# Deformable convolution: the first image's x held whole in the gather ring, and its early stage reordered

**Trace summary.** One profiled execution on the slowest core, in us unless ns is written; L12 is line 12 of the kernel. 1 busy time (PEld: TensorE's weight loads), 2 busy tenths in 40 slices (PEclk: granted clock), 3 DMA queues, 4 the chain that ended last, 5 costly groups with the idle time before them and its releaser, 6 DMA issues.

```text
span 3927.4 us, 63754 instructions
## 1 busy us (share of the span) xinstructions
PE 3551.4 (90%) x14742; PEld 2228.5 (57%) x14742; DVE 3189.0 (81%) x8651; ACT 2249.3 (57%) x4286; POOL 2739.7 (70%) x2600
## 2 busy tenths in 40 slices
PE   8789999999999989999999999998999888888888
PEld 5456555655555555555555555555555555555555
DVE  3388888878888888888887888888878888888887
ACT  4356555555555556555555555555655555555555
POOL 0077777777777777777777777777777777777775
PEclk9899999999999999999999999999999999999999
DMA  6599999999999999999999999999999999999997
GB/s 206 182 398 410 411 400 410 394 392 409 388 403 399 383 410 395 387 411 396 398 396 389 409 392 396 405 381 410 398 388 410 409 406 404 389 387 410 390 410 310
DMA packets 457326, 1518.82 MB, mean 387 GB/s; under 512 B 49433, under 2 KB 75033, under 8 KB 456729
## 3 DMA queue, kind: packets, MB, share of 16 engines
q0 software_dynamic: 373248, 1359.12, 87.4%
q1 hardware_dynamic: 83764, 156.98, 11.3%
HBM read 1399.51 MB, written 115.62 MB: 386 GB/s over the span
## 4 chain that ended last, share of the span: by engine, by line
DMA 51%; issue 26%; POOL 8%; DVE 8%; PE 5%; ACT 1%; POOLq 1%; DVEq 0%; ACTq 0%; SPq 0%
DMA corners<-corner_table,idx_cur 50%; POOL corners L356 8%; DVE val L578 5%; DVE corners L569 2%; PE acc L731 2%; PE zo L687 1%; PE acc L687 1%; POOLq L354 1%; DMA corner_table<-trow 0%; PE vt L720 0%; ACT trow L372 0%; PE xt L687 0%; DVE trow L517 0%; ACT val L403 0%; PE xt L701 0%
## 5 line engine op out<-in xcount | busy, mean ns | idle before, releaser
L356 POOL DMA_INDIRECT corners<-corner_table,idx_cur x2592 | 2737.8, 1056 | 1156.1 <-issue 894.8
L731 PE MATMUL acc<-val_c,w_cko 128*128 128x384 f32 x6912 | 2438.6, 498 | 2.4 <-ACT val_c L410 2.4
L569 DVE SCALAR_TENSOR_TENSOR corners<-corners,wts_cur 128x512 f32<-128x512 f32 x2592 | 1933.9, 746 | 570.9 <-DMA corners<-corner_table,idx_cur 360.5
L403 ACT ACTIVATE val<-corners,wts_cur 128x256 f32<-128x256 f32 x2592 | 1264.1, 508 | 949.0 <-DVE corners L569 873.8
L731 PEld LDWEIGHTS acc<-val_c,w_cko 128*128 128x128 f32 x6912 | 1286.4, 196 | 738.0 <-issue 65.3
L578 DVE SCALAR_TENSOR_TENSOR val<-corners,wts_cur,val 128x256 f32<-128x256 f32 x2592 | 1237.9, 478 | 38.7 <-ACT val L403 38.5
L720 PE MATMUL vt<-ident,val 128*128 128x128 f32 x5184 | 836.6, 282 | 342.6 <-DVE val L578 338.2
L720 PEld LDWEIGHTS vt<-ident,val 128*128 128x128 f32 x5184 | 606.5, 142 | 697.7 <-DVE val L578 481.6
L410 ACT COPY val_c<-vt 128x768 f32<-128x768 f32 x864 | 689.8, 798 | 444.2 <-PE vt L720 442.3
L687 PE MATMUL zo<-xbuf,woff_c 128*96 128x384 f32 x576 | 218.4, 500 | 0.0
L584 DVE MEMSET breath<- 128x16 f32 x2592 | 186.6, 72 | 0.0
(11 more groups left out here) (66 smaller groups left out, 712.0 us busy)
## 6 DMA issues: line engine op xcount, KB each, us to landing
corner_table<-trow SPq DMA_DIRECT2D x48, 1536.0 KB, 15.4
corners<-corner_table,idx_cur POOLq DMA_INDIRECT x2592, 17.1
out<-out_sb SPq DMA_DIRECT2D x96, 384.0 KB, 11.0
xbuf<-in_x SPq DMA_DIRECT2D x80, 384.0 KB, 6.9
xbuf<-in_x SPq DMA_DIRECT2D x4, 864.0 KB, 10.4
xbuf<-in_x SPq DMA_DIRECT2D x4, 672.0 KB, 8.6
corners<-in_L_conv_w SPq DMA_DIRECT2D x2, 1152.0 KB, 7.5
corner_table<-zeros SPq DMA_DIRECT2D x8, 192.0 KB, 5.9
```

Source lines behind the costliest of these rows:

```text
L356: nc.gpsimd.indirect_dma_start(out=corners[:, slot, j, :], out_offset=None, in_=tables[m], in_offset=bass.IndirectOffsetOnAxis(ap=idx_cur[ ...
L403: nc.scalar.activation(val[s % 2][:, j, :], corners[:, slot, j, 0:C], ACT.Copy, scale=wts_cur[par][:, col:col + 1]).then_inc(product, 1)
L569: nc.vector.scalar_tensor_tensor(rows[:, :, 0, :], rows[:, :, 1, :], wts_cur[par][:, col:col + 1], rows[:, :, 0, :], ALU.mult, ALU.add).th ...
L731: mm = nc.tensor.matmul(acc[oh][:, 0:GPIX], w_cko[:, half * TAPS + tap, oh * P:(oh + 1) * P], val_c[s % 2][:, half, :], start=(tap == 0 an ...
```

**Timings so far.**

| | before |
|---|---|
| time, median of 3 runs | 3929.32 us (3927.54 to 3930.4) |
| profiled execution, own time | 3929.21 us |
| profiled execution, span | 3927.4 us |
| TensorE (PE) busy | 3551.4 us, 90% |
| VectorE (DVE) busy | 3189.0 us, 81% |
| GpSimd (POOL) busy | 2739.7 us, 70% |
| ScalarE (ACT) busy | 2249.3 us, 57% |
| bytes moved by DMA | 1518.82 MB, mean 387 GB/s |
| gathers' share of 16 DMA engines | 87.4% |

**Reference program.**

```python
om = _conv3x3(x, w_off) + b_off[None, :, None, None]
off_x = om[:, 0:K]
off_y = om[:, K:2 * K]
mask = jax.nn.sigmoid(om[:, 2 * K:3 * K])
...
sy = off_y + ky[None, :, None, None] + gy[None]
sx = off_x + kx[None, :, None, None] + gx[None]
val = jax.vmap(_bilinear_sample)(x, sy, sx)
val = val * mask[:, None]
out = jnp.einsum('nckhw,ock->nohw', val, w.reshape(COUT, CIN, K))
inv = gamma * jax.lax.rsqrt(var + EPS)
out = out * inv[None, :, None, None] + (beta - mean * inv)[None, :, None, None]
return jax.nn.relu(out)
```

**Modification.** All of image 0's x is loaded into the ring, which has exactly its size, in 12 transfers. Rows are turned from there, through five PSUM banks instead of two, and two blocks ahead of the convolution; the convolution reads the ring too, in 24 steps of four rows, and a group whose rows cross a block's border becomes two matmuls. The raw output weights are loaded into the row buffers `trow` after the last table write of image 0, and turned after the last convolution. The gathers of image 0 wait for its own padding and table writes, and for the first six slots also for the convolutions that still read them. The loops of image 0's stage A become straight-line code. Table writes are counted per row buffer, so two can be under way.

```diff
-        trow = [sb(f"trow{i}", [W, ROWS + 1, 2, C]) for i in range(2)]
+        trow_all = [sb(f"trow{i}", [P, ROWS + 1, 2, C]) for i in range(2)]
+        trow = [t[0:W, :, :, :] for t in trow_all]
...
-        zo_early = [zo, acc[0]]
-        xt_early = [xt[:, :, :], acc[1][:, :].rearrange("p (r c) -> p r c", r=2)]
+        z_first = [zo, acc[0]]
+        t_first = [v.rearrange("p (r c) -> p r c", r=2)
+                   for v in (acc[1][:, :], vt[0][:, 0, :], vt[0][:, 1, :], vt[1][:, 0, :])] + [xt[:, :, :]]
...
+        x_ring = corners[:, :, :, :].rearrange("p r t c -> p (r t c)")\
+            .rearrange("p (i h q) -> p i h q", i=BPI, h=HALVES)
...
-            def free_rows(n, i):
+            def free_rows(n, i, par):
 
                 a = i + n * BPI
-                if not first_of_all(n, i):
-                    sp.wait_ge(table_written, a * 16)
+                sp.wait_ge(table_written[1 - par], (a + par) * 8)
...
+            for i in range(3):
+                load_block(i)
...
+            for i in range(3, BPI):
+                load_block(i)
+            sp.wait_ge(filled, 1)
+            pad_table(0)
+            for i in range(BPI):
+                write_table(0, i, i % 2)
+                if i > 0:
+                    free_rows(0, i, i % 2)
             for h in range(HALVES):
                 sp.dma_start(w_raw[:, h], w[h * P:(h + 1) * P].rearrange("o c a b -> o c (a b)")).then_inc(loaded_w, 16)
...
-            pool.wait_ge(padded, 16 * 5 * N)
-            pool.wait_ge(w_turned, W_BANKS)
             for m in range(N):
-                pool.wait_ge(table_written, 16 * BPI * (m + 1))
+                pool.wait_ge(padded[m], 16 * 5)
+                for par in range(2):
+                    pool.wait_ge(table_written[par], 8 * BPI * (m + 1))
...
+                            if m == 0 and par == 0 and s < RING:
+                                pool.wait_ge(z_ready, min(2 * (2 * s + 3), 2 * BPI))
...
+            copy_first(0)
+            copy_first(1)
...
+            for q in range(2 * BPI):
+                shift_partials(q // 2, q % 2, z_first[q % 2])
+                if q >= 2 and q % 2 == 0:
+                    sigmoid(q // 2 - 1)
+                if q + 2 < BPI:
+                    copy_first(q + 2)
+            sigmoid(BPI - 1)
             for k in range(W_BANKS):
                 act.wait_ge(w_turned, k + 1)
...
+            for q in range(2 * BPI):
+                if q > 0:
+                    take_offsets((q - 1) // 2, (q - 1) % 2, z_first[(q - 1) % 2])
...
+                if q + 2 < BPI:
+                    all_differences(q + 2)
...
+            turn_first(0)
+            turn_first(1)
+            for q in range(2 * BPI):
+                pe.wait_ge(z_free, q + 1)
+                convolve_first(q, range(4))
+                if q == 1:
+                    pe.wait_ge(loaded_sel, 16)
+                if q > 0:
+                    sum_taps((q - 1) // 2, (q - 1) % 2, z_first[(q - 1) % 2])
+                convolve_first(q, range(4, HALVES * 3))
+                if q + 2 < BPI:
+                    turn_first(q + 2)
+            sum_taps(BPI - 1, 1, z_first[1])
+            pe.wait_ge(xt_free, 2 + VISITS * BPI)
             pe.wait_ge(loaded_w, 16 * HALVES)
             for k in range(W_BANKS):
```

More of the change, by code:

```diff
@@ L133, in build @@
         w_bank = [vt[k // 2][:, k % 2, :] for k in range(4)]
-        flat_ring = corners[:, :, :, :].rearrange("p r t c -> p (r t c)")
-        w_raw = flat_ring[:, 0:HALVES * C * TAPS].rearrange("p (h c k) -> p h c k", h=HALVES, k=TAPS)
-        woff_raw = flat_ring[0:NOFF, HALVES * C * TAPS:(HALVES + 1) * C * TAPS].rearrange("p (c k) -> p c k", k=TAPS)
+        x_ring = corners[:, :, :, :].rearrange("p r t c -> p (r t c)")\
+            .rearrange("p (i h q) -> p i h q", i=BPI, h=HALVES)
+        flat_rows = [t[:, :, :, :].rearrange("p r d c -> p (r d c)") for t in trow_all]
+        w_raw = flat_rows[0].rearrange("p (h c k) -> p h c k", h=HALVES, k=TAPS)
+        woff_raw = flat_rows[1][0:NOFF, 0:C * TAPS].rearrange("p (c k) -> p c k", k=TAPS)
         loaded_conv = sem("loaded_conv")
@@ L145, in build @@
         filled = sem("filled")
-        padded = sem("padded")
+        padded = [sem(f"padded{i}") for i in range(N)]
+        x_first = [sem(f"x_first{i}") for i in range(BPI)]
         woff_done = sem("woff_done")
@@ L160, in build @@
         differed = sem("differed")
-        table_written = sem("table_written")
+        table_written = [sem(f"table_written{i}") for i in range(2)]
         edge_written = sem("edge_written")
@@ L232, in write_table @@
                 sp.dma_start(t[1:1 + W, ds(i * ROWS + 1, ROWS), :, :],
-                             trow[par][:, 0:ROWS, :, :]).then_inc(table_written, 16)
+                             trow[par][:, 0:ROWS, :, :]).then_inc(table_written[par], 16)
                 if isinstance(i, int) and i == 0:
@@ L260, in pass_block @@
                 if n is not None:
[L261 to L270, removed]
+                    free_rows(n, i, par)
                 if n is not None:
@@ L292, in load_next_first @@
                 def load_next_first():
-                    sp.wait_ge(carried, (n + 1) * BPI + 1)
+                    sp.wait_ge(carried, n * BPI + 1)
                     load_first(n + 1)
@@ L297, in pass_image, with load_block, pad_table @@
                 pass_block(n, m, BPI - 1, 1, (lambda: load_middle(n + 1, 1, 1)) if more else None)
-            sp.sem_inc(rows_free, 1)
+            def load_block(i):
+                sp.dma_start(x_ring[:, i, :, :], x_of[0][:, :, i * PIX:(i + 1) * PIX]).then_inc(x_first[i], 16)
+            def pad_table(n):
+                t = table_v[n]
+                sp.dma_start(t[1:1 + W, 0, 0, :], zeros[0:W, 0:C]).then_inc(padded[n], 16)
+                for col in (0, TW - 1):
+                    sp.dma_start(t[col, 0:H, :, :].rearrange("y d c -> y (d c)"), zeros[0:H, :]).then_inc(padded[n], 16)
+                    sp.dma_start(t[col, H, :, :].rearrange("d (a c) -> (d a) c", a=8),
+                                 zeros[0:16, 0:C // 8]).then_inc(padded[n], 16)
+            sp.sem_inc(rows_free, 2)
             sp.sem_inc(out_free, 1)
@@ L302, in _ @@
             sp.dma_start(ident[:, :], ident_in).then_inc(loaded_conv, 16)
-            sp.wait_ge(filled, 1)
-            load_first(0)
-            load_middle(0, 1, 1)
+            for i in range(3):
+                load_block(i)
             sp.dma_start(sel[:, :], sel_in).then_inc(loaded_sel, 16)
@@ L312, in _ @@
                              allow_slow_non_contiguous=True).then_inc(loaded_small, 16)
+            for i in range(3, BPI):
[6 more added lines that the diff above has]
+                    free_rows(0, i, i % 2)
             for h in range(HALVES):
                 sp.dma_start(w_raw[:, h], w[h * P:(h + 1) * P].rearrange("o c a b -> o c (a b)")).then_inc(loaded_w, 16)
[L315 to L323, removed]
+            load_first(1)
+            load_middle(1, 1, 1)
+            for n in range(1, N):
+                pad_table(n)
             for m in range(N):
@@ L327, in _ @@
                 sp.wait_ge(stored[h], 16 * BLOCKS)
-            sp.wait_ge(table_written, 16 * BLOCKS)
+            for par in range(2):
+                sp.wait_ge(table_written[par], 8 * BLOCKS)
             sp.wait_ge(edge_written, 16 * N)
-            sp.wait_ge(padded, 16 * 5 * N)
+            for n in range(N):
+                sp.wait_ge(padded[n], 16 * 5)
         @block.gpsimd
@@ L339, in _ @@
                 nc.gpsimd.memset(v[:, :, :], 0.0).then_inc(filled, 1)
-            pool.wait_ge(padded, 16 * 5 * N)
-            pool.wait_ge(w_turned, W_BANKS)
+            pool.wait_ge(woff_done, 1)
             for m in range(N):
-                pool.wait_ge(table_written, 16 * BPI * (m + 1))
+                pool.wait_ge(padded[m], 16 * 5)
+                for par in range(2):
+                    pool.wait_ge(table_written[par], 8 * BPI * (m + 1))
                 pool.wait_ge(edge_written, 16 * (m + 1))
@@ L383, in carry_rows @@
             def carry_rows(a, par):
-                act.wait_ge(x_loaded[1 - par], (a + par) * 16 + 32)
+                act.wait_ge(x_loaded[1 - par], (a + (par - BPI)) * 16 + 32)
                 act.wait_ge(xt_ready, a * VISITS + VISITS)
@@ L454, in _, with copy_first @@
             act.sem_inc(carried, 1)
[L456 to L474, removed]
+            def copy_first(i):
+                act.wait_ge(rows_free, i + 1)
+                for v, bank in enumerate(t_first):
+                    act.wait_ge(xt_ready, i * VISITS + (v + 1))
+                    rows = min(2, ROWS + 1 - 2 * v)
+                    nc.scalar.copy(trow[i % 2][:, 2 * v:2 * v + rows, 0, :], bank[0:W, 0:rows, :]).then_inc(xt_free, 1)
+            copy_first(0)
+            copy_first(1)
+            act.wait_ge(setup_step, 1)
+            nc.scalar.activation(bn_t[:, 1, :], bn_t[:, 0, :], ACT.Sqrt).then_inc(bn_root, 1)
```

(65 more changed lines are left out.)

**Outcome.** The edit hardly moved the run time (-0.35%).

| | before | after |
|---|---|---|
| time, median of 7 runs | 3929.07 us (3927.54 to 3930.4) | 3917.72 us (3908.49 to 3921.78) |
| ratio to before, 95% interval | | 0.9965 (0.9955 to 0.9975) |
| profiled execution, own time | 3929.21 us | 3917.99 us |
| profiled execution, span | 3927.4 us | 3915.4 us |

The kernel became faster by 11 us, where 42 were forecast, and its times now spread over 13 us instead of 3.

What follows compares the result with a forecast made beforehand. TensorE was taken to pace image 0's early work until 180 us, transfers the rest. Gathers 50 us earlier, less 8 us for stalls and straight-line code, gave 3887 us, 3870 to 3906 in 8 of 10 cases.

Steps and rivals of the forecast that it cites:

- The early stage's end: Image 0's convolutions: forecast to end near 152 us instead of 177, with gather 19 starting near 162 us, 18 landed.
- the ten steps with a turn: First ten of image 0's 24 convolution steps, which also turn rows: set at 7.3 us each, 73 us together.
- The allowance of 8 us: First ten convolution steps: set at 7.3 us each, not 6.5, for 8.9 us table writes and competing x loads.
- The ring's head start: Ring of 18 gathers, filled behind image 0's convolutions: full near 162 us instead of about 212, 50 us gained.
- 8 us off for stalls: Deduction from the 50 us gained, for stalls between engines and straight-line code replacing loops.
- 3 us of latency: Start of the gathers in the kernel before: some 3 us added to 24.5 us of transfer after the last table write.
- The step that failed: Everything after image 0's early stage: bound by transfers with unchanged bytes, so the whole gain was expected to last.
- The way to the other side: All 24 convolution steps held at 8.5 us: convolutions end at 217 us, time about 3944 us; slower given 0.04.
- late steps: Last fourteen of image 0's 24 convolution steps, without row turns: forecast at 4.7 us each, 66 us together.

**Why the prediction was wrong.**

Forecast were 3887 us, a gain of 42; measured were 3917.7, a gain of 11. The main cause of the small gain: the change moved ScalarE's main loop 44 instructions further into its program, so that at each jump back ScalarE stood twice in a row, each time until just after a transfer on the instruction queue. From 440 to 3000 us, with 15 such jumps, the instruction queue carried 241 transfers of 8192 bytes instead of 228. ScalarE stood 9 us at each jump instead of 4, and of the 38.5 us that the early stage had won at block 3, 14.6 were left at block 35. With two idle instructions added to ScalarE, which take the second stand away, the transfers fell to 226, the kernel took 3899.1 us instead of 3917.7, and of a lead of 38.7 us at block 3, 37.3 were left at block 35. With one idle instruction it took 3917.8 us. With 43 idle instructions added to the kernel before, that one rose from 3930.1 us to 3944.8.

ScalarE stands 4 us at each jump of its main loop of 391 instructions even in the kernel before, until 1.33 to 1.35 us after a transfer of 8192 bytes has ended, and doesn't stand at the jumps of its early loop of 50. The second stand, of 4.6 to 4.8 us in the changed kernel, came behind instruction 447 wherever the loop's head lay ahead of it by one, two or three instructions; in the kernel before, where this place is 46 instructions behind the head, none of its 15 passes shows there a gap of more than 0.4 us. That these transfers bring the instructions for which ScalarE stands is read from the name of their queue, from their times and from their number; no record says what one of them holds.

Point by point:

- **The early stage's end.** Forecast: convolutions end near 152 us, 19th gather near 162 with 18 landed. Measured: 156.6 and 166.1, the 18th landed at 165.2. The steps cost what the rows gave (the ten steps with a turn, without their stand, 6.5 us each). The allowance of 8 us on these ten steps for table writes against x loads was too small: there was one stand of 12.2 us, until the first table write and the small copy of one row behind it had landed, 14 us after their issue, beside full DMA engines. That the nine x loads issued ahead of them made them so slow is read from the windows, not tested.
- **The ring's head start.** The first 18 gathers, which fill the ring, were forecast to land 50 us earlier than before, and landed 47.5 us earlier; after 8 us off for stalls 42, of which 38 to 39 showed in the finished blocks 1 to 3. This part of the sum was sound. Its 3 us of latency stood in no row. In the trace of the kernel before, the gathers' first packet starts at 187.26 us, 3.15 us after the last table write has landed; the time that they helped to give, 212 us for a full ring in the kernel before, was 212.7.
- **The step that failed** is "What follows is bound by transfers, whose bytes don't change, so I expect the gain to last". The bytes didn't change (1518.82 MB in both), but the transfers' rate isn't the only thing that paces a block. In the chain of work that ended last, the gathers took 50% of the span before, 28% after, and 43% with the two idle instructions. The mean rate from 440 to 3000 us was 398 GB/s before, 394 after, and 398 again with the two instructions. TensorE had been busy 74.39 of 78 us in the window at 1000 us of the kernel before, so longer stands in the chain from VectorE through ScalarE to TensorE found little slack: they grew by 75 us in all (59.3 to 134.6), and the 32 blocks became 23.8 us longer. The forecast did set 8 us aside for stalls and for loops that become straight-line code, but once, in the early stage, and not for each pass of a loop that the diff doesn't touch.
- **The way to the other side** that the forecast named, table writes and loads that hold all 24 steps of the convolution at 8.5 us, didn't occur: late steps took 4.5 us.
- **What stays open.** Even with the two idle instructions the medians lie 31.0 us apart, not 42. Of that, 1.4 us go between blocks 3 and 35. Behind block 35 the lead falls by another 2.7 us, in the changed kernel and with the two instructions alike, while the kernel before with 43 idle instructions loses nothing there. The changed kernel's loops stand elsewhere in several engines' programs too; which of them it is wasn't tried.

**What to carry to other kernels.**

A change of straight-line code at the start of an engine's program moves every loop behind it, and a stand at a jump can grow with that: here from about 4 us to about 9, with the DMA engines full, though no run tested that the full engines make it so long. If a loop that wasn't touched takes longer after a change, look at the engines' "issue" stands at its jump, in times and length, before looking for contention, and shift the loop by a few idle instructions to see. Judge a change to the prologue by the lead at the first finished block and at the last one separately: the first says what the change is worth, the second what was lost on the way.

**What the runs showed of the hardware that had not been expected.**

Two instructions that do nothing were worth 18.6 us of 3918, and a single one nothing. A jump back of the main loop cost ScalarE about 4 us, at most 4.4, with one stand, and about 9, at most 9.4, when a second stand came one or two instructions behind the head of the loop (8.5 when it came three behind). A loop of 50 instructions jumped back without a stand. The times with the doubled stand are also less even: 3908 to 3923 us over 17 executions (the changed kernel, and that with one instruction) and 3935 to 3948 over four of the kernel before with 43 instructions, against 3895 to 3900 over four with the two instructions and 3927 to 3934 over the 20 of the kernel before. Why that is so wasn't tried.
